# Cross-attention and feed-forward on eight cores: the values' products ahead of the row sums

## The chip, the cores and the metric

The kernel runs on all 8 cores of one Trainium2 chip (trn2). The time is that of the slowest core on the device, in microseconds (us), as the median of several runs. Each core works on its own 4 of the 32 batch elements, and no core waits for another inside the kernel.

## The reference, cut to what matters

```python
# x: (32, 112, 256), ctx: (32, 375, 256); H = 16 heads, D = 64
lat = layernorm(_layernorm(x), ln_l_w, ln_l_b); c = layernorm(ctx, ln_c_w, ln_c_b)
q = lat @ Wq;  k, v = split(c @ Wkv)                     # per head (n, D), (s, D)
attn = softmax(clip(q @ k.T * D**-0.5, -11, 11), -1)
x = x + (attn @ v) @ Wo + bo
h = silu(r @ w1.T * w1_s) * (r @ w2.T * w2_s)            # r = _layernorm(x)
h = gelu(h @ h1.T * h1_s);  h = gelu(h @ h2.T * h2_s)
return x + h @ w3.T * w3_s
```

The softmax's denominator is not divided out of the probabilities. The kernel multiplies the values by the unnormalised exponentials (`pv`, on TensorE), forms the sum of the exponentials of every row (`sum_rows`, a product with ones), takes its reciprocal and multiplies (`reciprocal_of_sums` and `norm_o`, on VectorE).

## The kernel before

A core has E = 4 elements. The 16 heads of an element are 8 pairs, and the 32 pairs of the core are worked in 8 groups of 4 (GROUPS = 8, GROUP = 4), t = 0 to 7. Each engine has a program of its own, written out by hand; they meet at semaphores only.

TensorE runs group t in this order: `sum_rows(t - 1)` (line 691, the unit S), `pv(t - 1)` (line 704, the unit P), the scores of four pairs (`qk`, line 679), three V units of values (line 595, 128x512), four K units of keys (line 595, 128x376; in t = 1 to 6), in every second group the output projection W of a finished element (128x256), then transposes. In the last group, t = 7, a tiny product Z (line 754) stands between the scores and the V units: it needs a maximum over looked-at weights that VectorE computes (`look_for_low_bits`, line 1289). After t = 7 comes the rest of the attention, `last_attention_and_first_products`: S of group 7 (two pairs), the denominators of the last two pairs (line 714), P of group 7, the last values (line 723), a transpose (line 746), W of the last element, and then the feed-forward (lines 802 and 868).

VectorE runs in group t: `reciprocal_of_sums(t - 1)` (line 1198; it waits for S), `norm_o(t - 1)` (line 1207; it waits for P and for the reciprocal), in odd groups `split_ctx` (lines 1137 and 1139), in t = 7 the maximum of line 1289, then four clips (line 1180), the sums of each pair over its three chunks (lines 1190 and 1193), `tail_of_o` (line 1212) and layer norms. ScalarE runs the exponentials (line 993), `head_of_o` (line 960; it waits for `norm_o`), and copies V and K out of PSUM (lines 950 and 946).

PSUM has 8 banks. Two of them are a ring (RINGS = 2), used in turn by the units K, V, Q, S and P in the order of the list `USERS`: a unit's bank is its place in that list modulo 2. So each ring unit takes the bank of the ring unit two places ahead of it, and before its first matmul TensorE waits until the engine that reads that unit last has read it (`open_banks`, `user_before`, `frees`). For V and K this is ScalarE's copy, for S VectorE's reciprocal (`rden_ready`), for P VectorE's `norm_o` (`o_normed`). The places in `USERS` also give the values that `wait_ready` waits for. The scores use the other six banks, two to a pair.

In the ring of group t the order is S(t-1), P(t-1), V, V, V, K, K, K, K. `users_of_group(t)` builds it and must agree with the order in which TensorE's `group(t)` issues the units. The list `DRAIN`, for what follows group 7, is written separately.

Of the kernel before, what the change touches and what calls it, by code (L numbers as in the profile page):

```python
# [21 lines left out]
P = 128  # L22
# [67 lines left out]
def keys_of(t):  # L90

    e, half = divmod(t + 1, 2)
    return [(e, GROUP * half + n) for n in range(FIRST_KEYS - GROUP if t == 0 else 0, GROUP)] if t + 1 < GROUPS else []


def queries_of(t):
    return list(range(GROUP, PAIRS)) if t == 0 else []


def values_of(t):  # L100

    e, half = divmod(t, 2)
    return [(e,) + hc for hc in (V_HIGH if half else V_LOW)] if t else []


def output_of(t):

    return [t // 2 - 1] if t and t % 2 == 0 else []


def turns(t):

    return [t // 2 + 1] if t % 2 == 0 and t // 2 + 1 < E else []


def rows_of(t):

    return [ROWS_AT[t]] if t in ROWS_AT else []


def users_of_group(t):

    users = [("S", t - 1), ("P", t - 1)] if t else []
    users += [("QK", g) for g in PAIRS_OF[t]]
    values = [("V",) + u for u in values_of(t)]
    if t == GROUPS - 1:
        values.insert(0, ("Z", 0))
    users += values + [("K",) + u for u in keys_of(t)] + [("Q", m) for m in queries_of(t)]
    users += [("W", e) for e in output_of(t)] + [("X", e, k) for e in turns(t) for k in range(KC)]
    return users + [("T", e) for e in rows_of(t)]  # L130
# [151 lines left out]
def program(nc, io, out):  # L282
    ff_copy = nc.dram_tensor("ff_copy", [P, FF_COLS], F32, kind="Internal").ap()
    with ExitStack() as ctx:
# [161 lines left out]
        def wait_emptied(eng, unit, engine):  # L446
            eng.wait_ge(emptied[engine], count(engine, unit))
# [12 lines left out]
        with nc.Block() as block:  # L460
# [114 lines left out]
            def _(pe):  # L575
# [12 lines left out]
                def open_unit(unit):  # L588
                    open_banks(unit)
                    return bank(unit)  # L590
# [26 lines left out]
                def project_k(e, pairs):  # L617

                    spaces = [open_unit(("K", e, m)) for m in pairs]
                    for k in range(KC):  # L620
                        if 0 in pairs:

                            wait_emptied(pe, ("X", e, k), "D")
                        for m, ps in zip(pairs, spaces):
                            w = slice(m * P, (m + 1) * P)
                            last = in_three(ps[:, 0:SKE], [(wkv_hi[:, k, w], wkv_lo[:, k, w],
                                                            ctxT_hi[e % 2][:, k, 0:SKE], ctxT_lo[e % 2][:, k, 0:SKE])],
                                            start=k == 0, stop=k == KC - 1)
                            if k == KC - 1:
                                last.then_inc(unit_ready, 1)  # L630
# [18 lines left out]
                def project_v(e, half, c):  # L649
                    w = slice(INNER + half * 512, INNER + (half + 1) * 512)  # L650
                    ps = open_unit(("V", e, half, c))
                    s = slice(c * SP_, (c + 1) * SP_)
                    in_three(ps[0:SP_, :], [(ctxT_hi[e % 2][:, k, s], ctxT_lo[e % 2][:, k, s], wkv_hi[:, k, w], wkv_lo[:, k, w])
                                            for k in range(KC)]).then_inc(unit_ready, 1)

                def project_q(*ms):
                    spaces = [open_unit(("Q", m)) for m in ms]
                    for k in range(KC):
                        if 0 in ms:

                            pe.wait_ge(x_split, k + 1)
                        for m, ps in zip(ms, spaces):
                            w = slice(m * P, (m + 1) * P)
                            last = in_three(ps[:, 0:ROWS], [(wq_hi[:, k, w], wq_lo[:, k, w], xT_hi[:, k, :], xT_lo[:, k, :])],
                                            start=k == 0, stop=k == KC - 1)
                            if k == KC - 1:
                                last.then_inc(unit_ready, 1)

                def qk(g):
                    e, m = divmod(g, PAIRS)  # L670
                    wait_emptied(pe, ("K", e, m), "A")
                    if e == 0:
                        wait_emptied(pe, ("Q", m), "A")
                    open_banks(("QK", g))
                    for c in range(SC):
                        for first in (0, HALF):
                            for h in range(2):
                                rows = slice(h * D, (h + 1) * D)
                                last = nc.tensor.matmul(banks[first:first + HALF, slot_bank(g, h), c * NQ:(c + 1) * NQ],  # L679
                                                        keys[rows, m, c * SP_ + first:c * SP_ + first + HALF],  # L680
                                                        q_full[rows, m, e * NQ:(e + 1) * NQ], start=True, stop=True)
                                if c == SC - 1:
                                    last.then_inc(scores_ready, 1)

                def sum_rows(t):

                    ps = open_unit(("S", t))
                    for n, g in enumerate(SUMMED_OF[t]):
                        pe.wait_ge(chunks_summed, g + 1)
                        for h in range(2):  # L690
                            last = nc.tensor.matmul(ps[h * D:(h + 1) * D, n * NQ:(n + 1) * NQ], ones[0:SP_, :],  # L691
                                                    sums[:, g % SUMS, h, :], start=True, stop=True)
                    last.then_inc(unit_ready, 1)

                def pv(t):
                    e, half = divmod(t, 2)
                    ps = open_unit(("P", t))
                    for hc in V_HIGH if half else V_LOW:
                        wait_emptied(pe, ("V", e) + hc, "A")
                    for n, g in enumerate(SUMMED_OF[t]):  # L700
                        pe.wait_ge(clipped, g + 1)
                        for c in range(SC):
                            for h in range(2):
                                last = nc.tensor.matmul(ps[h * D:(h + 1) * D, n * NQ:(n + 1) * NQ], v[0:KEYS_IN[c], c, 2 * (g % PAIRS) + h, :],  # L704
                                                        probs[0:KEYS_IN[c], g % PROBS, h, c, :], start=c == 0, stop=c == SC - 1)
                    last.then_inc(unit_ready, 1)
# [27 lines left out]
                def project_o(e):  # L734

                    if e == 0:
                        pe.wait_ge(wo_cut, 2)
                    open_banks(("W", e))
                    pe.wait_ge(o_split, 2 * e + 2)
                    add_outputs(e, range(PAIRS))  # L740
# [9 lines left out]
                def sum_low_bits(i):  # L750

                    ps = open_unit(("Z", 0)) if i == 0 else open_ff(("Z", i))
                    pe.wait_ge(low_ready, i + 1)
                    nc.tensor.matmul(ps[0:1, 0:1], low_seen[:, i:i + 1], ones[:, 0:1], start=True, stop=True).then_inc(unit_ready, 1)
# [14 lines left out]

                def group(t):  # L770
                    if t:
                        sum_rows(t - 1)
                        pv(t - 1)
                    for g in PAIRS_OF[t]:
                        qk(g)
                    if t == 1:
                        pe.wait_ge(tails["VH"], 1)
                    if t == GROUPS - 1:
                        sum_low_bits(0)
                    for unit in values_of(t):  # L780
                        project_v(*unit)
                    for unit in keys_of(t):
                        if t == 0:
                            pe.wait_ge(tails["K%d" % (unit[1] // 2)], 1)
                        project_k(unit[0], (unit[1],))
                    for m in queries_of(t):
                        pe.wait_ge(wq_cuts[m // 2], 1)
                        project_q(m)
                    for e in output_of(t):
                        project_o(e)  # L790
                    for e in turns(t):
                        transpose_ctx(e)
                    for e in rows_of(t):
                        transpose_rows(e)
# [110 lines left out]
                for t in range(GROUPS):  # L905
                    group(t)
# [563 lines left out]
```

## Time and profile before

| | |
|---|---|
| median of 3 runs | 232.58 us (232.54 to 232.88) |
| the profiled execution | 232.39 us, span of its slowest core 230.3 us |
| spans of the eight cores | 227.8 to 230.3 us |
| TensorE busy | 222.9 us, 97% |
| VectorE busy | 158.4 us, 69% |
| ScalarE busy | 110.2 us, 48% |

The trace is that of core 0, the slowest. Times in it count from its first instruction. PE is TensorE's matmuls, PEld its weight loads, DVE VectorE, ACT ScalarE. A busy PE is modelled: matmuls overlap, so a record can be longer than the step to the next. The start of one stage to the start of the next is the better measure of what a stage takes.

### The profile page before, as it was taken

The numbers are of one execution on the slowest core, as the hardware profiler recorded it, in microseconds if no ns is written. First come the engines' busy times: TensorE is split into PE (matmuls) and PEld (weight loads), VectorE is DVE, ScalarE is ACT, GpSimd is POOL, SyncE is SP. The second block draws the span as 40 slices with busy tenths as digits, with TensorE's granted clock in tenths as the row PEclk, the third lists the DMA queues.
The fourth block names the chain that finished last, engine by engine and source line by source line (L and its number), as shares of the span: only waits on it lengthen the run. The fifth ranks groups of instructions, "written<-read, shape, count | busy, mean of one in ns | idle before, by whom it ended". The sixth has DMA issues, their size and how long they took to land.

```text
span 230.3 us, 5482 instructions; the slowest of 8 cores (227.8 to 230.3 us)
## 1 busy us (share of the span) xinstructions
PE 222.9 (97%) x2270; PEld 205.4 (89%) x2270; DVE 158.4 (69%) x359; ACT 110.2 (48%) x197; POOL 10.9 (5%) x46
## 2 busy tenths in 40 slices
PE   7999999999999999999999999999999999999990
PEld 7888899899899898998998997999999989999990
DVE  3999688998907998539978089957999731333242
ACT  2568686643524626487496686129551121212200
POOL 1000600005000050000000000000000000000000
PEclk9999999999999999999999999999999999999998
DMA  6999876766746787766767100999000000000002
GB/s 129 248 352 284 255 158 160 143 144 142 139 108 210 231 230 242 202 212 141 167 141 165 66 3 4 269 276 336 37 0 0 0 3 0 0 0 0 3 21 64
DMA packets 13098, 30.42 MB, mean 132 GB/s; under 512 B 1424, under 2 KB 2960, under 8 KB 12816
## 3 DMA queue, kind: packets, MB, share of 16 engines
q1 hardware_dynamic: 12672, 29.68, 47.9%
q8 instruction: 20, 0.33, 0.6%
q10 hardware_dynamic: 400, 0.36, 0.5%
q14 instruction: 6, 0.05, 0.1%
HBM read 29.58 MB, written 11.99 MB: 181 GB/s over the span
## 4 chain that ended last, share of the span: by engine, by line
PE 91%; DVE 6%; issue 1%; ACT 0%; POOL 0%; POOLq 0%; DVEq 0%; ACTq 0%
PE banks L595 35%; PE banks L802 28%; PE banks L679 9%; PE banks L704 8%; PE banks L868 3%; PE banks L691 3%; PE banks L579 3%; PE banks L603 1%; DVE wkv_lo L1301 1%; DVE x_n L1173 1%; DVE x_stats L1161 1%; PE banks L723 1%; PE banks L714 1%; PE banks L746 0%; DVE ctxT_lo L1155 0%
## 5 line engine op out<-in xcount | busy, mean ns | idle before, releaser
L1098 ACT ACTIVATE full<-banks,smalls 128x448 f32<-128x448 f32 x16 | 9.9, 635 | 39.3 <-PE banks L802 39.3
L993 ACT ACTIVATE probs<-banks 128x672 f32<-128x672 f32 x32 | 20.9, 736 | 14.2 <-PE banks L679 14.1
L1198 DVE RECIPROCAL rden<-banks 128x448 f32<-128x448 f32 (+1 forms) x8 | 22.3, 2782 | 3.2 <-PE banks L691 3.2
L802 PE MATMUL banks<-b_lo,h 128*128 128x448 f32 x64 | 23.4, 365 | 0.0
L802 PE MATMUL banks<-b_hi,h 128*128 128x448 f32 x64 | 23.4, 365 | 0.0
L802 PE MATMUL banks<-a_hi,ff_early 128*128 128x448 f32 x64 | 23.3, 364 | 0.0
L802 PE MATMUL banks<-a_lo,ff_early 128*128 128x448 f32 x64 | 23.2, 362 | 0.0
L946 ACT COPY keys<-banks 128x375 f32<-128x375 f32 x32 | 15.0, 472 | 15.5 <-PE banks L595 15.5
L679 PE MATMUL banks<-q_full,keys 64*64 64x112 f32 x768 | 21.3, 260 | 0.0
L950 ACT COPY v<-banks 128x512 f32<-128x512 f32 x24 | 14.1, 588 | 13.7 <-PE banks L595 13.7
L679 PEld LDWEIGHTS banks<-q_full,keys 64*64 64x64 f32 x768 | 18.9, 133 | 2.0 <-issue 0.6
L595 PE MATMUL banks<-ctxT_hi,wkv_hi 128*128 128x376 f32 x60 | 20.4, 340 | 0.1
L595 PE MATMUL banks<-ctxT_hi,wkv_lo 128*128 128x376 f32 x60 | 20.1, 335 | 0.0
L595 PE MATMUL banks<-ctxT_lo,wkv_hi 128*128 128x376 f32 x60 | 20.1, 335 | 0.0
L595 PE MATMUL banks<-wkv_hi,ctxT_hi 128*128 128x512 f32 x48 | 19.5, 407 | 0.0
L595 PE MATMUL banks<-wkv_lo,ctxT_hi 128*128 128x512 f32 x48 | 18.7, 390 | 0.0
L704 PE MATMUL banks<-probs,v 128*64 128x112 f32 x360 | 18.7, 259 | 0.0
L595 PE MATMUL banks<-wkv_hi,ctxT_lo 128*128 128x512 f32 x48 | 18.7, 390 | 0.0
L1180 DVE TENSOR_SCALAR probs<-probs 128x672 f32<-128x672 f32 x32 | 15.5, 508 | 4.2 <-ACT probs L993 2.8
L704 PEld LDWEIGHTS banks<-probs,v 128*64 128x64 f32 x360 | 17.7, 136 | 0.0
L1409 DVE CAST a_hi<-full 128x448 fp32r<-128x448 f32 x8 | 3.1, 394 | 17.6 <-ACT full L1098 17.6
L1245 DVE TENSOR_TENSOR x<-banks,x 112x256 f32<-112x256 f32 x4 | 1.7, 424 | 18.4 <-PE banks L595 18.4
(166 smaller groups left out, 491.9 us busy)
## 6 DMA issues: line engine op xcount, KB each, us to landing
ff_copy<-in_ff_dram SPq DMA_DIRECT2D x44, 256.0 KB, 5.3
ff_early<-ff_copy SPq DMA_DIRECT2D x12, 512.0 KB, 4.7
h<-ff_copy SPq DMA_DIRECT2D x8, 512.0 KB, 9.5
ctx_in<-in_ctx_dram SPq DMA_DIRECT2D x3, 384.0 KB, 14.0
raw_q<-in_wq_dram SPq DMA_DIRECT2D x4, 256.0 KB, 9.6
raw_o<-in_wo_dram SPq DMA_DIRECT2D x1, 1024.0 KB, 13.6
w<-ff_copy SPq DMA_DIRECT2D x1, 1024.0 KB, 15.7
raw_kv_K<-in_wkv_K_dram SPq DMA_DIRECT2D x3, 256.0 KB, 9.5
```

The lines of the kernel that those rows point to most:

```text
L579: nc.tensor.matmul(banks[:, 7, 0:P], ident[:], ident[:], start=True, stop=True)
L595: last = nc.tensor.matmul(out, a, b, start=start and n == 0, stop=stop and n == len(passes) - 1)
L679: last = nc.tensor.matmul(banks[first:first + HALF, slot_bank(g, h), c * NQ:(c + 1) * NQ], keys[rows, m, c * SP_ + first:c * SP_ + first + ...
L691: last = nc.tensor.matmul(ps[h * D:(h + 1) * D, n * NQ:(n + 1) * NQ], ones[0:SP_, :], sums[:, g % SUMS, h, :], start=True, stop=True)
L704: last = nc.tensor.matmul(ps[h * D:(h + 1) * D, n * NQ:(n + 1) * NQ], v[0:KEYS_IN[c], c, 2 * (g % PAIRS) + h, :], probs[0:KEYS_IN[c], g % ...
L802: made = nc.tensor.matmul(ps[:, cols], w_of(w[:, k, m * P:(m + 1) * P]), x_of(part[i][:, k, cols]), start=first and i == 0, stop=last and ...
L946: nc.scalar.copy(keys[:, m, 0:SK], bank(("K", e, m))[:, 0:SK]).then_inc(act_emptied, 1)
L950: nc.scalar.copy(v[:, c, 8 * half:8 * half + 8, :], bank(("V", e, half, c))[0:SP_, :].rearrange("p (h d) -> p h d", d=D)).then_inc(act_emp ...
L993: nc.scalar.activation(probs[:, g % PROBS].rearrange("p h c n -> p h (c n)"), banks[0:SP_, first:first + 2, 0:SC * NQ], ACT.Exp).then_inc( ...
L1098: nc.scalar.activation(full[:, m % 2, :], bank((name, m))[:, 0:ROWS], ACT.Gelu, scale=s[:, m:m + 1]).then_inc(act_emptied, 1)
L1180: nc.vector.tensor_scalar(p, p, float(np.exp(-CLIP)), float(np.exp(CLIP)), ALU.max, ALU.min).then_inc(clipped, 1)
L1198: nc.vector.reciprocal(rden[:, cols], bank(("S", t))[:, cols]).then_inc(rden_ready, 1)
```

## The change

In the order of the ring's units and in TensorE's program for every group t = 1 to 7, `pv(t - 1)` now stands ahead of `sum_rows(t - 1)`. The programs of VectorE and ScalarE, `DRAIN` and `last_attention_and_first_products` are as they were.

```diff
 def users_of_group(t):
 
-    users = [("S", t - 1), ("P", t - 1)] if t else []
+    users = [("P", t - 1), ("S", t - 1)] if t else []
     users += [("QK", g) for g in PAIRS_OF[t]]
...
                 def group(t):
                     if t:
+                        pv(t - 1)
                         sum_rows(t - 1)
-                        pv(t - 1)
                     for g in PAIRS_OF[t]:
                         qk(g)
```

## Rows read from the trace of the kernel before

**Rows 1.** The page, busy shares in 40 slices of the span, and TensorE's granted clock
```profile
PE   7999999999999999999999999999999999999990
DVE  3999688998907998539978089957999731333242
PEclk9999999999999999999999999999999999999998
```

**Rows 2.** The chain that ended last: start, us, what; group t = 2
```profile
51.40 0.92 PE banks L691 x16
52.31 2.32 PE banks L704 x48
54.63 2.56 PE banks L679 x96
57.19 11.30 PE banks L595 x66
```

**Rows 3.** Timeline of TensorE in t = 2: start, us, what, [idle before]
```profile
51.33 0.99 PE L691 MATMUL banks<-sums,ones 128*64 128x112 f32 x16
52.14 2.49 PE L704 MATMUL banks<-probs,v 128*64 128x112 f32 x48
54.56 2.63 PE L679 MATMUL banks<-q_full,keys 64*64 64x112 f32 x96
57.12 0.50 PE L595 MATMUL banks<-wkv_hi,ctxT_hi 128*128 128x512 f32 x1
...
61.33 0.33 PE L595 MATMUL banks<-ctxT_hi,wkv_hi 128*128 128x376 f32 x1
```

**Rows 4.** Timeline of VectorE, end of t = 1 and t = 2
```profile
52.36 2.96 DVE L1198 RECIPROCAL rden<-banks 128x448 f32<-128x448 f32 x1 [0.23 <-PE banks L691]
55.41 0.62 DVE L1207 TENSOR_TENSOR oT<-banks,rden 128x448 f32<-128x448 f32 x1
56.27 2.38 DVE L1180 TENSOR_SCALAR probs<-probs 128x672 f32<-128x672 f32 x4 [0.24 <-ACT probs L993]
```

**Rows 5.** Timelines of VectorE and TensorE where TensorE waited for VectorE
```profile
152.97 0.41 DVE L1257 TENSOR_SCALAR x_n<-x,x_mv,x_rstd 112x256 f32<-112x256 f32 x1
```
```profile
153.53 0.38 PE L746 MATMUL banks<-ident,x_n 112*128 112x112 f32 x2
```

**Rows 6.** Timelines of TensorE and of VectorE in t = 1
```profile
40.17 2.74 PE L679 MATMUL banks<-q_full,keys 64*64 64x112 f32 x96
42.84 0.50 PE L595 MATMUL banks<-wkv_hi,ctxT_hi 128*128 128x512 f32 x1
```
```profile
41.58 0.35 DVE L1137 CAST ctxT_hi<-ctx_f 128x384 fp32r<-128x384 f32 x1
...
43.31 1.76 DVE L1180 TENSOR_SCALAR probs<-probs 128x672 f32<-128x672 f32 x4
```

**Rows 7.** Timeline of TensorE, t = 7 and the end of the attention
```profile
136.08 2.63 PE L679 MATMUL banks<-q_full,keys 64*64 64x112 f32 x96
138.64 0.19 PE L754 MATMUL banks<-ones,low_seen 128*1 128x1 f32 x2
...
147.25 0.35 PE L595 MATMUL banks<-wo_hi,oT_hi 128*112 128x256 f32 x1
...
148.61 0.28 PE L595 MATMUL banks<-wo_hi,oT_lo 128*112 128x256 f32 x1
148.73 0.31 PE L595 MATMUL banks<-wo_hi,oT_hi 128*112 128x256 f32 x1
```

**Rows 8.** Timeline of VectorE, t = 7 and the end of the attention
```profile
136.94 0.62 DVE L1207 TENSOR_TENSOR oT<-banks,rden 128x448 f32<-128x448 f32 x1
137.48 0.16 DVE L1289 TENSOR_REDUCE low_seen<-low_parts 128x1 f32<-128x12 f32 x1
137.79 1.75 DVE L1180 TENSOR_SCALAR probs<-probs 128x672 f32<-128x672 f32 x3 [0.16 <-ACT probs L993]
...
144.23 0.41 DVE L1257 TENSOR_SCALAR x_n<-x,x_mv,x_rstd 112x256 f32<-112x256 f32 x1
144.56 1.55 DVE L1198 RECIPROCAL rden<-banks 128x224 f32<-128x224 f32 x1
...
148.22 0.39 DVE L1212 TENSOR_TENSOR oT_lo<-oT,oT_hi 128x224 fp32r<-128x224 f32 x1
```

**Rows 9.** Busy time by group t = 1, 2, 3: stretch, PE, PEld, DVE, ACT, POOL, PEclk, DMA
```profile
36.94:51.33 14.39, 14.39 (x204) 12.93 (x203) 13.60 (x24) 7.91 (x14) 0.00 (x0) 1.00 0.70 161
51.33:69.08 17.75, 17.75 (x233) 16.51 (x233) 11.10 (x24) 7.17 (x13) 2.93 (x15) 1.00 0.59 128
69.08:83.34 14.26, 14.26 (x203) 12.93 (x203) 12.75 (x32) 7.46 (x13) 0.89 (x5) 1.00 0.71 222
```

**Rows 10.** Waits in 36 to 150 us: us in total, times, longest
```profile
DVE rden L1198 <- PE banks L691: 3.2, 5, 1.2
PEld banks L691 <- issue: 1.2, 5, 0.4
```

## The prediction

> **What bounds the kernel now.** I began with the busy shares [rows 1]: PE is full from the first slices to the last, at the full granted clock, while DVE goes up and down. The chain that ended last [rows 2] then shows that the attention's groups are nothing but TensorE: S, P, the scores, the V and K units, each beginning where the last one ended, with no step of DVE or ACT between. So a group takes as long as its matmuls, and any pause of TensorE in it is added to the time. The matmuls stay the same in number and kind; S and P swap places. The question is only whether some wait, hidden until now, ends late.
>
> For that I read the timelines of both engines beside one another in one plain group, t = 2. TensorE [rows 3]: S at 51.33, P at 52.14, scores at 54.56, first V unit at 57.12. DVE [rows 4]: the reciprocal starts at 52.36, 0.04 us behind the last record of S (51.33 + 0.99 = 52.32), lasts 2.96, and `norm_o` starts at 55.41, though P had ended at 54.63. The reader should see that the slow reciprocal runs beside P today: S first gives DVE the length of P (54.56 - 52.14 = 2.42 us) as a head start. That S is what DVE waits for is seen in the waits: 5 of the reciprocals had an idle DVE ahead of them that S ended [rows 10].
>
> **What the change takes away.** Two things, and I price both at about nothing. P starts 0.81 us earlier (52.14 - 51.33), but its readers gain nothing: the exponentials of a group wait for scores, which come behind both S and P, as before, and `norm_o` waits for the reciprocal. S starts 2.42 us later, so it can no longer wait for the chunk sums of the last pair; it hardly does so now, since idle time of the weight loads ahead of S is 1.2 us in 5 places and is put down to issue [rows 10]. If all of that went, the gain would be 1.2 us; if the change from K's tiles to P's costs what that to S costs, it is nothing. I take nothing, as the idle time names no engine.
>
> **What the change adds: the pause ahead of the first V unit.** S now ends where P ended, at 54.63 in the times of t = 2. The reciprocal starts at 54.67, and `norm_o` follows as far behind it as now, 55.41 - 52.36 = 3.05 us later, at 57.72. It ends at 57.72 + 0.62 = 58.34. Who waits for it? The ring. Each unit takes the bank of the unit two places ahead. Before, the order S, P, V, V gave the first V unit the bank of S, free as soon as the reciprocal had read it (52.36 + 2.96 = 55.32, against 57.12), and the second the bank of P. Now the order is P, S, V, V: the first V unit takes the bank of P, which `norm_o` frees. From the end of a DVE operation to the first matmul that waited for it is 153.53 - (152.97 + 0.41) = 0.15 us [rows 5]. So the V unit starts at 58.34 + 0.15 = 58.49 and not at 57.12: a pause of 1.37 us, in which everything queued behind the wait on TensorE (all V, K and W units of the group, and through them the next group) stands still.
>
> The scores themselves don't pause: their banks are freed by the exponentials. The second V unit needs the bank of S, freed by the reciprocal at 54.67 + 2.96 = 57.63, so it is not late.
>
> Groups 2 to 6 all have 2.56 us of scores in the chain (t = 2 in [rows 2], and four more of the same length): 5 x 1.37 = 6.9 us. In t = 1 the scores take a little longer [rows 6], 42.84 - 40.17 = 2.67 us, so the pause there is 0.11 less: 1.26 us.
>
> Is DVE in time for S in each of them? Its load is the largest in t = 1, 13.60 us busy of a group of 14.39 [rows 9]; the group becomes about 1.3 us longer, DVE's work does not. It begins its group 2.42 us later and finds S 2.42 us later in the next, too, with 1.3 us more room. So the delay doesn't build up. The context's split in odd groups is queued behind `norm_o` on DVE, and the keys need it. It takes 43.31 - 41.58 = 1.73 us [rows 6] and now starts when the first V unit does, while the first K unit comes 61.33 - 57.12 = 4.21 us later [rows 3]. That is hidden. ACT's `head_of_o`, queued ahead of V's copies, waits for `norm_o` until 58.34 and is done well ahead of the end of the first V unit at about 58.49 + 1.4. POOL and SP's DMA queue are not moved; their waits on TensorE's units are met later by the same pauses as everything else.
>
> **Group 7 and the end.** Here Z waits for the maximum of line 1289, which follows `norm_o`'s start by 137.48 - 136.94 = 0.54 and lasts 0.16 [rows 8]. The reciprocal would start at 136.08 + 0.11 = 136.19, `norm_o` at 139.24, the maximum at 139.78, its end at 139.94, and Z at 140.09 instead of 138.64 [rows 7]: 1.45 us. Behind it the first V unit finds its bank free.
>
> What is late next: DVE itself. Its clips start at 137.79 today, 0.16 of which was a wait for the exponentials. Now they start right behind the maximum, at about 139.94, so DVE is 2.15 us late, while TensorE is only 1.45 late. From the clips on DVE is busy without a wait: layer norm, the last reciprocals, `norm_o`, and `oT_lo` at 148.22 + 0.39 = 148.61 [rows 8]. TensorE's pair 4 of the last W needs this: it starts at 148.73, 0.12 behind it, just when the twelve matmuls from 147.25 are through [rows 7]. There is no slack, so the other 0.70 us arrives in the time as well. Together 2.15 us.
>
> **The sum** against the profiled execution's own 232.39: 6.9 + 1.26 + 2.15 = 10.3 us, so 242.7 us. The median of the runs shown is 0.19 above that execution, which moves nothing here.
>
> Bounds: the restart of TensorE behind a DVE operation is 0.12 to 0.15 in the two places seen [rows 5, 7 and 8], and the 0.06 us between P's end and the scores' start may differ with S last (S's end trails P's start by 0.18). That is 0.1 a group either way, 0.7 in all. The 0.70 at the end may be nothing (if ACT or DVE has some slack that the order of records hides) or up to 1. With the 1.2 us of idle time ahead of S on the cheap side, and every bound at the same end, the likeliest case spans 242.7 - 0.7 - 0.7 - 1.2 = 240.1 to 242.7 + 0.7 + 0.3 = 243.7.
>
> **A rule on the clock.** The granted clock is 1.00 in every group [rows 9]; no pause of TensorE between 36 and 150 us is there to test it. The Trainium skill, TensorE: Matmul & The Clock Gate, section A second HAM failure mode: psum-queue depth-cycling, tells of a kernel where short idle times of the PE between bursts that cycle through PSUM banks made its clock go back and forth. This change makes just such pauses. By that rule the sum is too small; by the rows it stands.
>
> **The rivals.**
> - The clock falls behind the pauses (the mechanism of the rule above). Price: at 1.2 instead of 2.4 GHz the three V units of a group, 4.21 us [rows 3], take 4.2 us more. One such group gives 242.7 + 4.2 = 246.9, all seven 272. For it: seven new idle times. Against it: each is 1.4 us in 15 to 19 us of full work. Chance 0.05.
> - The pause is only as long as the reciprocal: if the V unit needed just the bank of S, it would start at 57.63 + 0.15 = 57.78, a pause of 0.66 in six groups. With 2.15 at the end, 232.39 + 6 x 0.66 + 2.15 = 238.5. The list of banks speaks against it. Chance 0.06.
> - Faster: TensorE does wait for DVE's sums or for K's copies ahead of S today, in the 1.2 us of rows 10, and P in front fills that; and the reciprocal's chain is over ahead of the V unit. Then 231.2. It decides by whether reciprocal and `norm_o` fit into the 2.56 us of the scores; they need 3.7, so it would take a V unit that doesn't wait for either. Chance 0.04.
> - The change does nothing, as both waits are covered: 232.4. It needs the same luck. Chance 0.03.
>
> **Chances and range.** The forecast, 242.7, has 0.82. For 8 in 10 I take 240.5 to 245.2: the low end gives up only the case of every bound at once, the high end adds a clock that falls for part of one group. It leaves out most of the rivals (0.18). A measurement of this kernel can tell about 0.2% from no change. Faster 0.04, within 0.2% 0.03, slower 0.93.
>
> **What would show it.** Right: in each of t = 1 to 6 some 3.9 us from the first scores to the first V matmul instead of 2.56, with idle time of TensorE that line 1207 of DVE ends; every reciprocal with an idle DVE ahead of it that S ended; in t = 7 Z at 4.0 us behind the scores' start; W's pair 4 waiting for line 1212; the granted clock at 1.00; the feed-forward unchanged in length. Wrong: V units that start 2.56 us behind the scores; V units that start right behind line 1198; matmuls of the V units with twice their 0.23 us step; or a pause ahead of K units, which would mean that DVE's split came too late.

## The result, and the profile after

| | before | after |
|---|---|---|
| median on the device | 232.56 us (232.46 to 232.88) | 241.59 us (241.52 to 241.94) |
| the profiled execution, span of its slowest core | 232.39 us, 230.3 us | 241.52 us, 239.6 us |
| TensorE busy | 222.9 us, 97% | 222.9 us, 93% |

The change makes the kernel slower: the ratio is 1.0388, with a 95% interval of 1.0375 to 1.0401, or 9.03 us (8.7 to 9.3). TensorE does the same work in the same busy time and has new pauses. In some executions of a kernel the cores of one die, or of both, show a lower granted clock and the time is longer; all ratios in this document leave such executions out.

The page of the changed kernel: busy shares, the granted clock, and the costliest groups where idle time is large (answers to [rows 1]).

```profile
PE   7899999797999897997997997999999999999991
PEclk9999999999999999999999999999999999999997
...
L1198 DVE RECIPROCAL rden<-banks 128x448 f32<-128x448 f32 (+1 forms) x8 | 22.2, 2781 | 17.2 <-PE banks L691 17.2
...
L595 PE MATMUL banks<-wkv_hi,ctxT_hi 128*128 128x512 f32 x48 | 19.5, 407 | 7.3 <-DVE oT L1207 7.3
```

DVE now sits idle for 17.2 us ahead of the reciprocals (3.2 before), since S comes later, and TensorE sits idle for 7.3 us ahead of V's first matmul, where it never was before.

The chain of waits of the changed kernel, group t = 2 (answers to [rows 2]; start, us, what):

```profile
52.74 2.47 PE banks L704 x48
55.21 0.79 PE banks L691 x16
56.02 2.97 DVE rden L1198
59.07 0.64 DVE oT L1207
59.71 0.04 issue
59.75 11.42 PE banks L595 x66
```

Before, the chain of this group was TensorE alone. Now it leaves TensorE behind S, goes through the reciprocal and `norm_o`, and comes back at the first V unit. The scores have dropped out of the chain: they are over before VectorE is.

The timeline of TensorE in the same group (answers to [rows 3]):

```profile
52.67 2.54 PE L704 MATMUL banks<-probs,v 128*64 128x112 f32 x48
55.04 0.94 PE L691 MATMUL banks<-sums,ones 128*64 128x112 f32 x16
55.91 2.63 PE L679 MATMUL banks<-q_full,keys 64*64 64x112 f32 x96
59.75 0.50 PE L595 MATMUL banks<-wkv_hi,ctxT_hi 128*128 128x512 f32 x1 [1.21 <-DVE oT L1207]
```

and of VectorE (answers to [rows 4]):

```profile
56.02 2.96 DVE L1198 RECIPROCAL rden<-banks 128x448 f32<-128x448 f32 x1 [1.46 <-PE banks L691]
59.07 0.62 DVE L1207 TENSOR_TENSOR oT<-banks,rden 128x448 f32<-128x448 f32 x1
```

From the first scores to the first V matmul it is 59.75 - 55.91 = 3.84 us, against 2.56 before: a pause of 1.28 us (the 1.21 in brackets is counted from the modelled end of the scores' last record). The reciprocal starts 0.11 us behind the scores' first record, as the prediction had it.

Group 7, TensorE and then VectorE (answers to [rows 7] and [rows 8]):

```profile
143.98 2.63 PE L679 MATMUL banks<-q_full,keys 64*64 64x112 f32 x96
147.99 0.19 PE L754 MATMUL banks<-ones,low_seen 128*1 128x1 f32 x2 [1.38 <-DVE low_seen L1289]
...
163.07 0.38 PE L746 MATMUL banks<-ident,x_n 112*128 112x112 f32 x2
```

```profile
147.68 0.16 DVE L1289 TENSOR_REDUCE low_seen<-low_parts 128x1 f32<-128x12 f32 x1
147.76 1.34 DVE L1180 TENSOR_SCALAR probs<-probs 128x672 f32<-128x672 f32 x3
...
149.19 0.51 DVE L1180 TENSOR_SCALAR probs<-probs 128x672 f32<-128x672 f32 x1
...
154.07 1.55 DVE L1198 RECIPROCAL rden<-banks 128x224 f32<-128x224 f32 x1
```

Z is 147.99 - 143.98 = 4.01 us behind the scores' start, against 2.56: 1.45 us. From the scores of group 7 to the last transpose it is 163.07 - 143.98 = 19.09 us, against 153.53 - 136.08 = 17.45: 1.64 us in all.

**Where the 9 us went.** Six pauses of 1.28 us are 7.7 us, group 7 with the end of the attention is 1.64, together 9.3, which is also the difference of the two spans. The own times of the two profiled executions differ by 9.1 and the medians by 9.0. Two small differences outside these stages nearly cancel: group 1 starts 0.14 us later after the change (37.08 against 36.94), and from the last transpose to the end of the span it is 76.53 us and not 76.77.

### The profile page after: what moved, and what is told of

Read it like the earlier page. It is cut to its first block, busy times and chain, and to the rows that moved or that the text cites. A ratio compares the mean times of both kernels' runs of the same rounds, so it can differ in the third digit from the quotient of the medians.

```text
span 239.6 us, 5482 instructions; the slowest of 8 cores (237.4 to 239.6 us)
## 1 busy us (share of the span) xinstructions
PE 222.9 (93%) x2270; PEld 204.5 (85%) x2270; DVE 157.0 (66%) x359; ACT 111.0 (46%) x197; POOL 10.8 (5%) x46
## 4 chain that ended last, share of the span: by engine, by line
PE 78%; DVE 17%; DMA 1%; issue 1%; ACT 0%; DVEq 0%; ACTq 0%
PE banks L595 34%; PE banks L802 26%; DVE rden L1198 9%; PE banks L704 8%; PE banks L868 3%; PE banks L691 3%; DVE oT L1207 2%; DMA ctx_in<-in_ctx_dram 1%; PE banks L603 1%; PE banks L679 1%; DVE wkv_lo L1301 1%; DVE x_n L1173 1%; DVE x_stats L1161 1%; PE banks L723 0%; PE banks L714 0%
## 5 line engine op out<-in xcount | busy, mean ns | idle before, releaser
L1198 DVE RECIPROCAL rden<-banks 128x448 f32<-128x448 f32 (+1 forms) x8 | 22.2, 2781 | 17.2 <-PE banks L691 17.2
L595 PEld LDWEIGHTS banks<-wkv_hi,ctxT_hi 128*128 128x128 f32 x48 | 9.0, 188 | 10.3 <-DVE oT L1207 7.1
L1180 DVE TENSOR_SCALAR probs<-probs 128x672 f32<-128x672 f32 x32 | 14.4, 504 | 2.0 <-ACT probs L993 1.7
```

The source lines that it names most:

```text
L595: last = nc.tensor.matmul(out, a, b, start=start and n == 0, stop=stop and n == len(passes) - 1)
L1180: nc.vector.tensor_scalar(p, p, float(np.exp(-CLIP)), float(np.exp(CLIP)), ALU.max, ALU.min).then_inc(clipped, 1)
L1198: nc.vector.reciprocal(rden[:, cols], bank(("S", t))[:, cols]).then_inc(rden_ready, 1)
```

## The experiments

Theory: the pause ahead of the V unit is the part of VectorE's chain (reciprocal, `norm_o`) that sticks out from under the scores, because S no longer has P behind it as cover and because the V unit took over P's bank. Rivals: P ahead of S costs as such; the bank alone matters; VectorE's delay builds up; the clock falls. Each run is compared with runs of the kernel before on its own chip, whose medians were 233.79, 236.18 and 232.52 us for the three sets; so the differences count and not the absolute times in the expectations.

**Group 7 alone, and groups 1 to 6 alone.** Is the cost a sum of separate pauses?

```diff
     users = [("S", t - 1), ("P", t - 1)] if t else []
+    if t == 7:                 # the other kernel: t < 7
+        users.reverse()
...
-                        sum_rows(t - 1)
-                        pv(t - 1)
+                        for unit in ((pv, sum_rows) if t == 7 else (sum_rows, pv)):
+                            unit(t - 1)
```

> The kernel before, with P ahead of S in group 7 alone. My theory, from the trace of the changed kernel: Z waits 1.45 us for the maximum that follows norm_o, and VectorE's further lateness adds 0.2 us at W, 1.6 us in all: 234.2 us (the recorded prediction had 2.15: 234.7). A rival in which the changed order costs nothing where Z rather than a V unit stands behind the scores: 232.6.

> P ahead of S in groups 1 to 6, and the old order in group 7. My theory: six pauses of 1.28 us, none growing from group to group, nothing at the end: 232.6 + 7.7 = 240.3 us. If VectorE's delay were carried from group to group into the end of the attention, the end would still be late by 0.2 us or more and the time would be 240.5 to 241.6.

Group 7 alone: 235.69 against 233.79 us, ratio 1.0087 (1.0071 to 1.0104), so 1.9 us (1.7 to 2.4). In its trace the stretch from the scores of group 7 to the last transpose is 157.06 - 137.98 = 19.08 us, again 1.63 over the kernel before. The theory's 1.6 is what the trace shows and lies just below the interval of the times; the recorded 2.15 lies inside the interval, but the trace does not show it.

Groups 1 to 6: 241.56 us, ratio 1.0337 (1.0319 to 1.0354), so 7.8 us (7.5 to 8.3) where 7.7 was expected. The same stretch of group 7 is 163.01 - 145.53 = 17.48 us, that of the kernel before. So nothing is carried from group to group.

**The order without the banks, and the banks without the order.** In both kernels P and S of groups 0 to 6 exchange their places in the ring of two banks; the first is the changed kernel with this, the second the kernel before.

```diff
     if user in RING:
-        return [RING.index(user) % RINGS]
+        swapped = user[0] in "SP" and user[1] < GROUPS - 1
+        return [(RING.index(user) + swapped) % RINGS]
```

> TensorE's order of the change (P, S), but P and S of groups 0 to 6 exchange their banks in the ring, so that the first V unit again takes the bank of S. My theory (the bank decides which VectorE operation ends the pause): the V unit waits for the reciprocal alone, 0.11 + 2.96 + 0.06 - 2.56 = 0.57 us in six groups; P now takes the bank of the last K unit and waits about 0.6 us for ScalarE's copy in groups 2 and 4 and 0.3 in group 6; group 7 costs 1.6 as before. 232.6 + 3.4 + 1.5 + 1.6 = 239.1 us. Rival (a late S costs the same whatever the banks): 241.6.

> The old order (S, P), but with the banks of S and P of groups 0 to 6 exchanged, so that the first V unit takes the bank of P. My theory: norm_o is over at 56.03 and the V unit comes at 57.12, so no pause there; S waits about 0.6 us for ScalarE's copy of the last K unit in groups 2 and 4, 0.3 in group 6: 234.1 us. Rival (having P's bank is what costs, whatever the order): six pauses more, 240 us or above.

The order alone: 240.42 us, ratio 1.0284 (1.0267 to 1.0301), 6.6 us. Its waits of TensorE (us in total, times, longest; line 1199 is the reciprocal, 947 the copy of K):

```profile
PE banks L596 <- DVE rden L1199: 3.0, 6, 0.5
PE banks L580 <- POOL ident L554: 1.5, 1, 1.5
PE banks L705 <- ACT keys L947: 1.5, 3, 0.6
PE banks L755 <- DVE low_seen L1290: 1.4, 1, 1.4
```

and the V unit in the timeline, 60.34 - 57.21 = 3.13 us behind the scores, a pause of 0.57:

```profile
57.21 2.63 PE L680 MATMUL banks<-q_full,keys 64*64 64x112 f32 x96
60.34 0.50 PE L596 MATMUL banks<-wkv_hi,ctxT_hi 128*128 128x512 f32 x1 [0.50 <-DVE rden L1199]
```

With S's bank the V unit waits for the reciprocal and not for `norm_o`, and the pause is 0.57 us (3.13 - 2.56) and not 1.28: the bank decides which operation ends it. What this saves, 6 x 0.71 = 4.3 us, is in part given back at P, which now takes the bank of the K unit just ahead of it and waits for ScalarE (1.5 us in three groups).

The banks alone: 235.52 us, ratio 1.0078 (1.0062 to 1.0095), 1.7 us. Its waits of TensorE:

```profile
PE banks L580 <- POOL ident L554: 1.5, 1, 1.5
PE banks L692 <- ACT keys L947: 1.5, 3, 0.6
PE banks L640 <- DVE ctxT_hi L1150: 0.2, 1, 0.2
```

There is no wait at a V unit, though that unit has P's bank. In the old order `norm_o` is in time. So neither the bank nor the order costs the 7.7 us alone: the late S does 6 x 0.57 = 3.4 of it whatever the bank, and the bank adds 6 x 0.71 on top only when S is late.

**A cheap operation in place of the reciprocal.** The attention is not divided by its sums in these two kernels (the last two pairs excepted). One is the changed kernel, one the kernel before.

```diff
-                    nc.vector.reciprocal(rden[:, cols], bank(("S", t))[:, cols]).then_inc(rden_ready, 1)
+                    nc.vector.tensor_scalar(rden[:, cols], bank(("S", t))[:, cols], 1.0 / 600.0, None, ALU.mult).then_inc(rden_ready, 1)
```

> The changed kernel, with the reciprocals of groups replaced by a multiplication by a constant (so the attention is not divided by its sums); by the row of norm_o, same shape, it should take about 0.6 us and not 2.96. My theory (the pause is the part of VectorE's chain behind S that is longer than the scores' 2.56 us): the chain is 0.11 + 0.6 + 0.1 + 0.62 + 0.06 = 1.5 us, no pause is left: 232.4 us. Rival (a V unit that takes the bank of P costs as such, or P ahead of S does): 237 us or above.

> The kernel before with the same replacement (the attention is not divided by its sums). My theory: the reciprocal was hidden beside P, so nothing moves but perhaps 0.1 us at the end: 232.5 us, and within 0.5 us of the changed kernel with the replacement. Rival (VectorE's load holds the kernel before as well): 2 us or more faster than 232.6.

The changed kernel with this: 236.76 us, ratio 1.0060 (1.0012 to 1.0108); the kernel before with this: 234.66 us, ratio 0.9993 (0.9930 to 1.0056). By its interval the first of these is 0.3 to 2.5 us slower than the kernel before. But on that chip the runs of the kernel before that count were themselves spread from 233.1 to 236.4 us. Both traces, in the new order and in the old, have one and the same pause of TensorE inside the scores of t = 5, 1.5 us (core 0) and 1.6 us (core 6). There ScalarE had waited 3.2 and 3.3 us for a transfer of feed-forward weights (`ff_early`), and its exponentials freed the scores' banks late. That pause is no part of the change; whether it makes the whole spread is not shown. Both kernels ran again on another chip.

> The changed kernel with the group reciprocals replaced by a multiplication by a constant, once more, beside a steadier kernel before. My theory: no pause, the time of the kernel before within 0.5 us. Rival (P ahead of S costs as such): 4 us or more over it.

> The kernel before with the same replacement, once more. My theory: the time of the kernel before within 0.3 us. Rival (the reciprocal costs the old order something too): 1 us or more faster.

Ratios 0.9998 (0.9980 to 1.0016) and 0.9992 (0.9976 to 1.0009), that is -0.05 us (-0.5 to 0.4) and -0.2 us (-0.6 to 0.2). The changed kernel with the cheap operation, TensorE and then VectorE in t = 2:

```profile
55.92 2.63 PE L679 MATMUL banks<-q_full,keys 64*64 64x112 f32 x96
58.48 0.50 PE L595 MATMUL banks<-wkv_hi,ctxT_hi 128*128 128x512 f32 x1
```

```profile
56.04 0.62 DVE L1198 TENSOR_SCALAR rden<-banks 128x448 f32<-128x448 f32 x1 [3.29 <-PE banks L691]
56.75 0.62 DVE L1207 TENSOR_TENSOR oT<-banks,rden 128x448 f32<-128x448 f32 x1
```

The V unit is back at 2.56 us behind the scores, since `norm_o` is over at 57.37. P ahead of S costs nothing when the chain fits under the scores, and the reciprocal cost the old order nothing.

**A longer chain.** One operation of 0.62 us more ahead of each reciprocal of groups 0 to 6, in both orders.

```diff
+                    if t < GROUPS - 1:
+                        nc.vector.tensor_scalar(rden[:, cols], bank(("S", t))[:, cols], 1.0 / 600.0, None, ALU.mult).then_inc(rden_once, 1)
+                        dve.wait_ge(rden_once, t + 1)
                     nc.vector.reciprocal(rden[:, cols], bank(("S", t))[:, cols]).then_inc(rden_ready, 1)
```

> The changed kernel with one short operation more (a multiplication by a constant, 0.62 us and 0.09 to the next) ahead of each reciprocal of groups 0 to 6. My theory (VectorE's chain from S to norm_o has no room): each pause grows by 0.71 us, 7 x 0.71 = 5.0 us on top of the changed kernel, 9.0 + 5.0 = 14.0 us over the kernel before, 246.6 us, with pauses of 2.0 us at the full granted clock. Rival (the clock falls behind pauses of this length): V units with a granted clock under 1 and a time above 248.

> The kernel before with the same short operation. My theory (the old order has 1.8 us of room ahead of the first V unit and about 0.9 ahead of Z): no pause appears, and only the end of the attention moves, by about 0.25 us: 232.8 us. Rival (VectorE has no room in the old order either, so the order was not what mattered): 5 us more, 237.6 us.

In the old order: 232.41 us, ratio 1.0003 (0.9987 to 1.0019). The room is there: no V unit and no Z waits for VectorE. The slowest core has one pause, 0.8 us inside the scores of t = 5, behind exponentials that a transfer of feed-forward weights had made late; the kernel before has one there too, on one of its cores (0.4 us, core 6).

In the new order: 252.47 us, ratio 1.0866 (1.0828 to 1.0903), 20.0 us over the kernel before and not 14. The pause itself grew as expected (62.61 - 58.11 = 4.50 us from scores to V, so 1.94):

```profile
58.11 2.63 PE L679 MATMUL banks<-q_full,keys 64*64 64x112 f32 x96
62.61 0.50 PE L595 MATMUL banks<-wkv_hi,ctxT_hi 128*128 128x512 f32 x1 [1.87 <-DVE oT L1210]
```

The other 6 us are the clock. The seven stretches of V units of this kernel on its slowest core, core 1 (stretch, us, busy of PE, PEld, DVE, ACT, POOL, then the granted clock):

```profile
44.84:50.63 5.79, 5.79 (x19) 4.60 (x19) 5.58 (x16) 1.62 (x3) 0.00 (x0) 0.71 0.81 161
...
62.61:66.84 4.23, 4.23 (x18) 3.49 (x19) 4.09 (x12) 1.73 (x3) 0.00 (x0) 1.00 0.47 124
82.33:88.13 5.80, 5.80 (x19) 4.66 (x19) 5.63 (x15) 1.72 (x3) 0.00 (x0) 0.71 0.79 250
100.11:104.34 4.23, 4.23 (x18) 3.49 (x19) 4.09 (x12) 1.73 (x3) 0.00 (x0) 1.00 0.75 182
119.83:125.67 5.84, 5.84 (x18) 4.62 (x19) 5.65 (x15) 1.72 (x3) 0.00 (x0) 0.71 0.67 185
137.85:142.06 4.21, 4.21 (x18) 3.49 (x19) 4.07 (x12) 1.73 (x3) 0.00 (x0) 1.00 0.00 0
157.37:163.28 5.91, 5.91 (x20) 4.44 (x19) 5.52 (x22) 1.44 (x3) 0.00 (x0) 0.71 0.00 1
```

Behind four of the seven pauses the three V units took 5.8 to 5.9 us at a mean clock of 0.71, and 4.2 at full clock behind the other three. That is about 1.6 us each, 6.3 us; with 7 x 0.66 = 4.6 for the pauses and the change's own 9.0 it makes 19.9 of the 20.0 us. So the rival on the clock holds at pauses of 1.9 us (2.1 at Z). Over all eight cores the clock fell behind 27 of the 56 pauses, and not in the same groups on every core. In the changed kernel itself the seven stretches have a clock of 1.00 each, on all eight cores; that of t = 2 on core 0:

```profile
59.75:64.01 4.26, 4.26 (x19) 3.49 (x20) 4.12 (x12) 1.72 (x3) 0.00 (x0) 1.00 0.57 136
```

**The reciprocals twice.** Groups 0 to 6, in both orders.

```diff
+                    if t < GROUPS - 1:
+                        nc.vector.reciprocal(rden[:, cols], bank(("S", t))[:, cols]).then_inc(rden_once, 1)
+                        dve.wait_ge(rden_once, t + 1)
```

> The changed kernel with the reciprocals of groups 0 to 6 done twice, one behind the other. My theory: 3.05 us more in each of seven groups, 241.6 + 21.4 = 263.0 us, with pauses of 4.3 us at a granted clock of 1.00. Rival (the clock falls behind pauses): the granted clock of the V units falls under 1 and the time is above 265.

> The kernel before with the reciprocals of groups 0 to 6 done twice. My theory: the old order has 1.8 us of room between the reciprocal's end and the first V unit, so 3.05 us more make a pause of 1.3 in six groups and, with Z and the end, 2.4 in group 7: 232.6 + 7.8 + 2.4 = 242.8 us, about the time of the changed kernel. Rival (VectorE has room enough in the old order): 232.6 to 234.

The two kernels have two runs each, on the chip with the spread. The new order: 276.28 us, ratio 1.18 (1.16 to 1.19), so some 42 us (38 to 45) over the kernel before. The theory's 263.0 is 30.4 over and the rival's 265 is 32.4 over, so the rival holds. The pauses are 4.28 us (6.84 - 2.56) as the theory said. On the slowest core, core 6, all seven stretches of V units ran at 0.64 to 0.71 and took 5.8 to 6.5 us, against 4.2 to 4.3 at full clock; inside one of them the granted clock was 0.50, the lower of the two levels, 1.2 GHz:

```profile
69.50:71.00 1.50, 1.50 (x5) 1.11 (x5) 1.43 (x5) 0.59 (x1) 0.00 (x0) 0.50 0.85 229
```

The old order: 250.04 us, ratio 1.067 (1.053 to 1.081), so some 16 us (12 to 19) over the kernel before, where I expected 10.2. In t = 3 the pause is the expected one, 1.25 us (82.07 - 78.26 = 3.81). In t = 2 of core 6, the slowest, it is 2.69 (61.50 - 56.25 = 5.25), and in its timeline VectorE is why:

```profile
54.19 1.07 DVE L1113 BATCH_NORM_STATS2 stats<-ctx_in 128x6 f32<-128x256 f32 x3
55.30 0.32 DVE L1116 BATCH_NORM_AGGREGATE mv<-stats 128x2 f32<-128x6 f32 x3
55.53 2.93 DVE L1199 RECIPROCAL rden<-banks 128x448 f32<-128x448 f32 x1
```

The reciprocal starts straight behind the statistics with no wait for S. In the odd groups VectorE had 13.6 and 12.75 us of work in some 14.3 [rows 9]; 3 us more don't fit, and what is left over delays the next group. On the slowest core the clock fell behind the three longest pauses (2.7 us in t = 2, 3.0 in t = 4, 2.1 at Z) and not behind the 1.7 us of t = 6; on core 0 it fell behind that of t = 4 alone. My expectation had left out both, VectorE's full load and the clock.

## Why the prediction was right, and where a term was off

The forecast was 242.7 us, 10.3 over the profiled execution; the median was 241.59, 9.0 over. It lies inside the range, and the mechanism is the one forecast. By its steps:

- **TensorE alone sets the time; any pause adds to it.** So it was: busy time stayed at 222.9 us and the span grew by the pauses.
- **Nothing is gained by the earlier P or by a later S.** The starts of S and P before (51.33 to the scores at 54.56, 3.23 us) and of P and S after (52.67 to 55.91, 3.24 us) take the same time. The 1.2 us of idle weight loads that I had put on the cheap side bought nothing: after the change there are 0.8 us ahead of P and 0.4 ahead of S, also put down to issue.
- **The V unit waits for `norm_o` because of the bank.** Shown by the four combinations of order and banks: 0, 1.7, 6.6 and 9.0 us. The split of the blame is finer than I had put it: of each 1.28 us, 0.57 belong to the reciprocal and would be there with either bank.
- **1.37 us a pause, 1.26 in t = 1.** Measured 1.28 in each. The term that was off is TensorE's restart behind a DVE operation: I took 0.15 us, while in t = 2 it is 59.75 - (59.07 + 0.62) = 0.06, and 0.05 or 0.06 in t = 3 to 6. In t = 1 it was 0.16 (44.26 - 43.48 - 0.62), and there the forecast held. This made the sum 0.5 us too large.
- **No build-up on VectorE.** Shown by groups 1 to 6 alone: 7.8 us, and an unchanged end.
- **Z, 1.45 us late.** Measured 1.45.
- **The step that missed: "From the clips on DVE is busy without a wait", so the other 0.70 us arrives in the time as well.** It was 0.19 (1.64 - 1.45). In the old order the four clips of group 7 lie behind the exponentials, one by one, as these rows show: ScalarE before, the fourth clip before, and ScalarE after.

```profile
137.03 2.60 ACT L993 ACTIVATE probs<-banks 128x672 f32<-128x672 f32 x4 [0.32 <-PE banks L679]
139.67 0.51 DVE L1180 TENSOR_SCALAR probs<-probs 128x672 f32<-128x672 f32 x1
```

```profile
144.93 2.60 ACT L993 ACTIVATE probs<-banks 128x672 f32<-128x672 f32 x4 [0.32 <-PE banks L679]
```

  Before, the exponentials end at 139.63 and the fourth clip starts at 139.67; from the first clip, at 137.79, to the fourth it is 1.88 us. After, they end at 147.53, ahead of even the first clip, and from the first to the fourth (147.76 to 149.19) it is only 1.43 us. VectorE began its clips 2.07 us late by the scores' start (3.78 against 1.71 us), found the exponentials done and made up 0.45 us; what is left is 1.62 us, against the measured 1.64. The bounds had allowed for just this, a slack of DVE that the order of records hides; the sum had not. The gaps between grouped clips can't be seen in a row that merges three of them, and I had read "1.75 for 3" as work. From the fourth clip to the reciprocal of group 7 the two kernels agree (144.56 - 139.67 = 4.89, 154.07 - 149.19 = 4.88). That W's pair 4 would wait for line 1212 held: it starts at 158.18, 0.06 us behind the end of `oT_lo` at 157.73 + 0.39 = 158.12.
- **The clock stays at full.** Right for this change's pauses: 1.00 in all 56 stretches of V units, seven on each core. But I had given the rival 0.05 with no measured margin, and with 0.66 us more of pause it held behind about half of the pauses. Its price was too high, 4.2 us a group: a stretch whose clock fell took 1.6 us more in the longer chain, as its mean clock was 0.71 and not 0.50. The Trainium skill (TensorE: Matmul & The Clock Gate, section A second HAM failure mode: psum-queue depth-cycling) tells of a clock that goes back and forth over short idle times of the PE; the trace of the longer chain agrees, and that of the changed kernel, with pauses of 1.28 us, shows none of it.

The two misses had the same sign, 0.5 us each; together they are nearly all of the 1.1 us between forecast and median.

## What to carry to other kernels

Swapping two units of a rotation moves two things: when each one's reader starts, and which reader frees the next unit's buffer. Cost both against the work that lies between, here 2.56 us of scores over a chain of 3.84 us; put the unit with the slow reader first. Which buffer the next unit takes decides which reader it waits for; here that was worth 0.71 us a group, but only when the slow reader had started late. When several items on an engine are merged in one row, ask whether each of them waited: an engine that gets late takes such gaps back.

## What was not expected of the hardware

A pause of TensorE of 1.9 us is already enough for the clock to fall at times: behind 27 of 56 such pauses over the eight cores (longer chain), and never behind the 56 pauses of 1.3 to 1.5 us in the changed kernel. It fell behind all 56 pauses of 4.3 to 4.4 us (reciprocals twice, new order). In the old order with the reciprocals twice it fell on none of the eight cores behind 1.7 us (t = 6), on four behind 2.1 us (Z), on five behind 2.7 us (t = 2) and on all eight behind 3.0 us (t = 4). In the longer chain a fall cost 1.6 us, nearly as much as the pause. The same pause can have either outcome: in t = 2 of that kernel, core 0 ran the V units at full clock in 4.21 us, core 6 in 5.78 us at 0.70. What decides it is open. The restart behind VectorE was 0.05 or 0.06 us in t = 2 to 6 and 0.16 in t = 1 of the same kernel; in t = 1 the V units behind it took 4.17 us and in t = 2 4.26, so most of the difference is gone by the first K unit. Why is open. No run here was faster than the kernel before by more than its interval; a version that beats it was not found, which fits a TensorE that had no pause between 36 and 150 us to give back.
